# Second norm of a transformer block: two of the four additions of the gated output to x move from VectorE to GpSimd

## The diff under test

The gated products of the second half go to `xc` in on-chip memory (SBUF) instead of PSUM. Their two additions to `x_all` are made by GpSimd, behind its weight splits, and counted by a new semaphore `added`; TensorE's mean of the second half waits for it. The first half is as before. The later waits on `gated` are lower by 2, since two of its counts are gone.

```diff
@@ TensorE
                 if i == 0:
                     pe.wait_ge(gated, KC + 1)
                     keep_busy(GATED_MORE)
-                pe.wait_ge(gated, 2 * KC * (i + 1))
+                pe.wait_ge(*((added, KC) if i else (gated, 2 * KC)))
                 stat([x_all[:, c, half(i)] for c in range(KC)], mean(i)).then_inc(ln_pe, 1)
@@ VectorE
             for i in range(2):
                 for c in range(KC):
-                    STT(by_batch(gated_ps[:, c, half(i)]), by_batch(ps[:, YB, c * TOK + i * HALF:c * TOK + i * HALF + HALF]), col("out_b", c),
+                    STT(by_batch(xc[:, c, half(1)] if i else gated_ps[:, c, half(0)]), by_batch(ps[:, YB, c * TOK + i * HALF:c * TOK + i * HALF + HALF]), col("out_b", c),
                         ada_half(GATE1, c, i), Ad, M).then_inc(gated, 1)
-                for c in range(KC):
-                    dve.wait_ge(gated, 2 * KC * i + c + 1)
-                    TT(x_all[:, c, half(i)], x_all[:, c, half(i)], gated_ps[:, c, half(i)], Ad).then_inc(gated, 1)
+                if i == 0:
+                    for c in range(KC):
+                        dve.wait_ge(gated, c + 1)
+                        TT(x_all[:, c, half(0)], x_all[:, c, half(0)], gated_ps[:, c, half(0)], Ad).then_inc(gated, 1)
             ada_add(SCALE2)
             center(2)
@@ GpSimd
             for k in range(KC):
                 split(ih_hi[:, k, :], ih_lo[:, k, :], ih_raw[:, k, :], ihsp)
-            pool.wait_ge(gated, 8)
+            for c in range(KC):
+                pool.wait_ge(gated, 2 * KC + c + 1)
+                TT(x_all[:, c, half(1)], x_all[:, c, half(1)], xc[:, c, half(1)], Ad).then_inc(added, 1)
+            pool.wait_ge(added, KC)
             pool.wait_ge(xo_dn, 1)
```

More of the change, by code:

```diff
@@ L283, in build @@
             "first_hi", "first_v", "mod_pool", "gi_late", "brz_s"))
-        l_pe, l_dve, l_act, l_prep, rk_pe, rk_act, rk_dve, rk_pool, drv, last_row, mean_pe, centred, keys_pe, keys_act, rest_rows, beta_s, first_rows, gi_left, in_first, bh_s, wp_s, early_hi, early_lo, early_q, second_k, sq_s, brp_s = (sem(n) for n in (
+        l_pe, l_dve, l_act, l_prep, rk_pe, rk_act, rk_dve, rk_pool, drv, last_row, mean_pe, centred, keys_pe, keys_act, rest_rows, beta_s, first_rows, gi_left, in_first, bh_s, wp_s, early_hi, early_lo, early_q, second_k, added, sq_s, brp_s = (sem(n) for n in (
             "l_pe", "l_dve", "l_act", "l_prep", "rk_pe", "rk_act", "rk_dve", "rk_pool", "drv", "last_row", "mean_pe", "centred", "keys_pe",
-            "keys_act", "rest_rows", "beta_s", "first_rows", "gi_left", "in_first", "bh_s", "wp_s", "early_hi", "early_lo", "early_q", "second_k", "sq_s", "brp_s"))
+            "keys_act", "rest_rows", "beta_s", "first_rows", "gi_left", "in_first", "bh_s", "wp_s", "early_hi", "early_lo", "early_q", "second_k", "added", "sq_s", "brp_s"))
         def col(name, i):
@@ L847, in beside @@
                     block_product(key_ps, wk_sb, t - KEY_STEP, 0, KEY_BLOCKS).then_inc(keys_pe, 1)
-            pe.wait_ge(gated, 10)
+            pe.wait_ge(gated, 8)
             pe.wait_ge(eye_s, 3)
@@ L1541, in _ @@
             scaled_ffn(early)
-            dve.wait_ge(gated, 10)
+            dve.wait_ge(gated, 8)
             for c in range(KC):
@@ L1865, in _ @@
             for c in range(KC):
-                pool.wait_ge(gated, 11 + c)
+                pool.wait_ge(gated, 9 + c)
                 r = TT(xtb[:, late, c, :].rearrange("p t b -> p b t"), by_batch(ysc[:, c, :])[:, :, late], by_batch(xo[:, c, :])[:, :, late], Ad)
```

## What the kernel has to compute

```python
ada = (timestep_embed @ ada_w + ada_b)[:, None, :]
shift1, scale1, gate1, shift2, scale2, gate2 = jnp.split(ada, 6, axis=-1)
...
attn_out = attn_out @ out_w + out_b
x = x + gate1 * attn_out
x2 = _ln(x) * (1.0 + scale2) + shift2
h = jax.nn.gelu(x2 @ ffn_w1 + ffn_b1, approximate=False)
x = x + gate2 * (h @ ffn_w2 + ffn_b2)
```

## The kernel as it stood

| what | value |
|---|---|
| time, median of 3 (lowest to highest) | 278.9 us (278.54 to 279.07) |
| profiled execution, its own time | 278.56 us |
| its span on the slowest core (all cores) | 276.6 us (275.3 to 276.6) |
| busy, share of the span: PE | 96% |
| DVE | 82% |
| ACT | 43% |
| POOL | 52% |
| granted TensorE clock, lowest of the cores | 0.998 |

### Profiler output for the unedited kernel

The page is one execution under the profiler, slowest core; times in us unless marked ns, Lnnn a source line. Parts: engine busy times, 40 slices in busy tenths (PEclk is TensorE's granted clock), DMA queues, the critical chain, the costliest instruction groups (busy, mean ns, idle before and its releaser), DMA issues.

```text
span 276.6 us, 13436 instructions; the slowest of 8 cores (275.3 to 276.6 us)
## 1 busy us (share of the span) xinstructions
PE 264.7 (96%) x5332; PEld 222.2 (80%) x5332; DVE 226.6 (82%) x1361; ACT 119.7 (43%) x564; POOL 144.2 (52%) x403
## 2 busy tenths in 40 slices
PE   8999999999999999999997999999999999999996
PEld 7777797879889889999995777777777877777775
DVE  4769688876777665555548999999999999999996
ACT  3677673542774553343355332324232243222321
POOL 3637959999152655666540444444443434433332
PEclk9999999999999999999999999999999999999999
DMA  6988799620000000000000000000000000000000
GB/s 153 305 260 277 218 272 339 225 98 2 2 1 2 4 5 4 5 2 4 7 2 2 2 4 2 6 12 6 2 6 2 13 2 4 5 14 2 6 2 13
DMA packets 5439, 15.86 MB, mean 57 GB/s; under 512 B 1024, under 2 KB 1664, under 8 KB 5248
## 3 DMA queue, kind: packets, MB, share of 16 engines
q1 hardware_dynamic: 5088, 14.94, 17.8%
q10 hardware_dynamic: 288, 0.06, 0.1%
HBM read 14.74 MB, written 0.26 MB: 54 GB/s over the span
## 4 chain that ended last, share of the span: by engine, by line
PE 52%; DVE 41%; issue 3%; ACT 2%; DVEq 0%
PE ps L452 18%; PE ps L759 8%; DVE ps L1678 6%; PE ps L581 6%; PE ps L951 5%; DVE ps L1683 4%; DVE cubed L1692 4%; DVE th_h L1672 4%; DVE cubic L1688 3%; PE ps L557 3%; PE ps L768 2%; PE ps L459 2%; PE ps L576 2%; DVE s_p L1722 1%; DVE s_p L1734 1%
## 5 line engine op out<-in xcount | busy, mean ns | idle before, releaser
L581 PE MATMUL ps<-idle 128*128 128x128 bf16 x1016 | 86.0, 218 | 0.4 <-DVE s_bp L1628 0.2
L951 PEld LDWEIGHTS ps<-th_h,J_h 128*128 128x128 f16 x2048 | 61.7, 96 | 27.5 <-ACT th_h L1239 26.6
L951 PE MATMUL ps<-th_h,J_h 128*128 128x48 f16 (+1 forms) x2048 | 73.4, 176 | 5.4 <-ACT th_h L1239 0.8
L581 PEld LDWEIGHTS ps<-idle 128*128 128x128 bf16 x1016 | 58.6, 96 | 1.2 <-DVE s_bp L1628 0.4
L1239 ACT ACTIVATE th_h<-ps 128x16 f16<-128x16 f32 x127 | 23.5, 185 | 81.6 <-DVE ps L1678 81.6
L1692 DVE TENSOR_TENSOR_SCAN cubed<-cubic 128x64 f32<-128x64 f32 x128 | 36.7, 287 | 0.0
L1947 POOL TENSOR_TENSOR V__148<-Pp,Kt 128x64 f32<-128x64 f32 x32 | 10.2, 318 | 48.5 <-DVE Pp L1748 48.5
L759 PE MATMUL ps<-hp,hh_b 128*128 128x32 f16 (+2 forms) x768 | 32.1, 176 | 1.3 <-DVE hp L1578 0.6
L759 PEld LDWEIGHTS ps<-hp,hh_b 128*128 128x128 f16 x768 | 25.8, 96 | 4.3 <-DVE hp L1578 2.9
L1678 DVE SCALAR_TENSOR_TENSOR ps<-ps,cubed 128x16 f32<-128x16 f32 x127 | 23.5, 185 | 1.5 <-PE ps L951 0.2
L1683 DVE SCALAR_TENSOR_TENSOR ps<-ps,cubed 128x16 f32<-128x16 f32 x127 | 23.5, 185 | 0.0
(11 more groups left out here) (272 smaller groups left out, 645.5 us busy)
## 6 DMA issues: line engine op xcount, KB each, us to landing
raw<-qkv_w SPq DMA_DIRECT2D x6, 768.0 KB, 9.1
raw_wo<-out_w SPq DMA_DIRECT2D x4, 512.0 KB, 12.1
raw<-qkv_w SPq DMA_DIRECT2D x3, 512.0 KB, 8.3
f_raw<-ffn_w SPq DMA_DIRECT2D x2, 512.0 KB, 13.9
f_raw<-ffn_w SPq DMA_DIRECT2D x1, 1024.0 KB, 15.0
ada_sb<-ada_w SPq DMA_DIRECT2D x1, 768.0 KB, 15.0
hh<-w_hh SPq DMA_DIRECT2D x1, 768.0 KB, 16.0
ih_raw<-w_ih SPq DMA_DIRECT2D x1, 768.0 KB, 4.2
```

Of the source, the lines that this page charges most:

```text
L581: pe.matmul(ps[:, bank, 512 - P:512], idle[:, :], idle[:, :], start=False, stop=False, skip_group_check=True)
L951: return pe.matmul(copies(bank, c * B, many), J_h[:, w_, kk, c * P:c * P + P], repeated(th_h[:, k % 2, part, kk * B:kk * B + B], many), st ...
```

## Measured

Slower: a run takes 1.4% more time than it did.

The kernel after takes 283.49 us (median of 6 executions, 280.81 to 284.94) against 279.16 us (6 executions, 278.54 to 280.06) for the kernel before, run beside it: a ratio of 1.014, 95% interval 1.0105 to 1.0176. It is slower by 1.4%, far more than the forecast 279.5, and its executions lie up to 4 us apart where those of before lie within 1.6. The ratios of this document are estimated from executions in the faster of the chip's two states alone and are not the quotients of the medians (here that would be 1.0155).

What follows compares the result with a forecast made beforehand. The prediction took the second norm's chain of waits between VectorE and TensorE as the bound: 278.9 us plus about 0.55 us for the later second mean gives 279.45, predicted as 279.5 us, range 279.0 to 280.1.

Steps and rivals of the forecast that it cites:

- Where the change acts: Second norm, VectorE and TensorE handing work to each other, hidden by nothing else; slower by over 0.2% given chance 0.50.
- Additions of this size taking GpSimd 0.47 to 0.52 us each: Second-half additions on GpSimd: the pair should end near 70.00 to 70.05 us, 0.5 to 0.55 us later than VectorE's.
- The delay of about 0.55 us: Second norm: the later second mean, ending near 70.8 instead of 70.24 us, delays norm, first FFN product and the rest.
- The two small terms: Longer gaps between GpSimd and TensorE could add 0.1 us; a product written to on-chip memory could give back less.
- No term for the clock: TensorE waiting for the second mean: the sum held waits and operation times, and nothing for a change of clock.
- GpSimd being busy until 69.01 us: GpSimd's input-weight split ahead of the additions: ends at 69.01 us, just after the second half's first product is ready.
- The strongest counter-case: Second norm: GpSimd's additions take 0.35 us each and tie with VectorE's, earlier first half shortens squares and root: 278.7 us.

## Looking back

### Why the prediction was wrong, and what the main cause is

The main cause of the 1.4% is TensorE's clock. With the two additions on GpSimd, TensorE's mean of the second half waits for the end of GpSimd's queue of weight splits. When that queue ends late on a core, TensorE stands idle, and its granted clock can then fall to the lower level, 0.50, for some 6 to 10 us in the traces of two other kernels that have this wait. Three things show it:

- In the kernel after itself, the two executions whose slowest core kept a clock of 1.000 took 280.81 and 280.95 us, 0.6% above the 279.16 of before; the four with 0.982 or 0.988 took 282.91 to 284.94 us.
- With 20 matmuls on an unused tile in that gap and nothing else changed, the kernel takes 1.0041 of the time before (1.0029 to 1.0053) instead of 1.014 (1.0105 to 1.0176), and no core's clock is below 0.994. Each ratio is to the kernel before, run beside it, but the two were not taken beside each other. Together with the first point, 0.8 to 1.0% of the 1.4% is the clock.
- In a kernel with the queue made 1.78 us longer, two executions in which the slowest core began the mean at the same time, within 0.13 us, had spans of 283.4 us without such matmuls and 279.1 us with 30 of them.

No execution of the kernel after with a lower clock was traced. That the same wait stands ahead of its falls is inferred from these runs and from the traces of the kernels with the wait made longer or held.

Both parts are needed. The queue alone, with all additions left on VectorE and two of them held until it ends, gave a ratio of 1.0041 (1.0011 to 1.0071), the additions on GpSimd behind a queue without two 1.78 us split parts gave 1.001 (1.0001 to 1.002), and the two together 1.014.

The Trainium skill, page "TensorE: Matmul & The Clock Gate", section "What's actually happening", says that the throttled state is the default one and that activity releases it, with levels of 1.2 and 2.4 GHz. The traces agree: granted clocks of 0.50 and 1.00, with the fall during an idle stretch of 3.29 us or up to 1.5 us after one of 1.23 us, and in the pair above no fall once the stretch was filled.

Point by point:

- Where the change acts: that the second norm lies open on the critical path, and that the change was more likely to make the kernel slower than faster, was right.
- Additions of this size taking GpSimd 0.47 to 0.52 us each: the pair took 0.87 us, 0.43 each, a little less than forecast, against 0.48 for VectorE's pair. The Trainium skill, page "GPSIMD Engine Reference", section "Engine selection", calls GpSimd about 2x slower than VectorE for additions of two tensors; the traces agree: 0.87 / 0.48 = 1.8.
- The delay of about 0.55 us that "should pass on nearly whole": that it passes on was right. Where GpSimd is early, the second mean begins 0.29 us later after the first product (2.26 instead of 1.97 us), and the multiplication by the reciprocal root 0.17 us later (4.70 instead of 4.53); where GpSimd is late, these are 0.93 and 0.81 us. So 0.12 us is caught up in both cases. The size was off: 0.17 us on an early core, because GpSimd begins on the first product while VectorE makes the second, and 0.81 us on a late one.
- The two small terms, a longer gap between GpSimd and TensorE and a cheaper product in on-chip memory, came to nothing: the gap ahead of the mean is 0.04 us in both kernels, and the pair of products takes 0.60 us instead of 0.61.
- No term for the clock: this is the step that failed and that made the miss. The prediction added up waits, and what an idle TensorE brings stood in it at nothing, without a reason. The four executions with a fallen clock lie 2 to 4 us above the two others. The kernel before has matmuls on an unused tile at just this place, three of them behind the first addition, which should have been the hint.
- GpSimd being busy until 69.01 us, just after the first product is ready: this step failed too, and it opened the wait. It took the end of the queue from one core of one execution as if it were fixed. On the late cores the queue starts from the landing of a weight block and runs 30 us without a wait. In the profiled execution after, it ended at 71.03 us on the slowest core, 0.5 us behind both products, and was early on others. The kernel's time is that of its slowest core, so of eight such ends the last one counts. In the trace of before the eight cores already had ends from 66.4 to 69.0 us to be read.
- The strongest counter-case, a tie at 278.7 us with GpSimd early and additions of 0.35 us: with the shortened queue GpSimd was early on all eight cores of the trace, and still the norm was 0.17 us longer and the time 1.001 of before. That this kernel took 278.73 us is chance, as before took 278.3 beside it. In the change itself GpSimd is not early on every core.

It was also shown that the wait alone is enough for a fall of the clock, though not for most of the loss. With all four additions left on VectorE, and two of them only held until GpSimd's splits are done, three executions of ten took 281.6 to 284.13 us with a core at 0.982 or 0.988, while the others took 278.47 to 279.62.

Left open: the two executions after in which the slowest core had its full clock are still 1.7 us above before. In the traced one, 0.8 us is lateness in the norm and 1.4 us was there already at the first projection, behind a late transfer of x; no other trace shows that delay, and its further causes were not followed. The other one was not traced. The kernel before was run neither with the shortened queue nor with the added matmuls.

### What to carry to other kernels

An operation that moves to an engine with idle time gets that engine's queue with it: look on every core, not one, for when the queue ahead of it ends and what starts that queue, above all a DMA. A wait that opens on TensorE is to be priced twice, by its length and by the clock that may fall behind it; matmuls on an unused tile can fill such a wait. In the kernel with the longer queue TensorE still waited 1.08 us behind 1.84 us of them, so they delayed nothing on that core; where 1.28 us of them met a wait of 0.5 us, they made the norm 0.4 us longer. Here 1.28 us of them were worth about 2.8 us in all (1.0% of 279). And moving an engine's bulk work out of one place puts it beside other work: check which operations then run at the same time on VectorE and GpSimd.

### What the runs showed of the hardware that I had not expected

- The fall of the clock after an idle stretch is not certain. In one execution (all additions on VectorE, held back by the splits) core 0 was idle for 1.23 us and core 4 for 1.24 us; core 0 then ran at half clock until about 78 us and had a span of 280.1 us, and core 4 kept a mean clock of 1.000 and had 277.3 us. In the kernel with the additions ahead of the splits all eight cores were idle for 2.03 to 2.04 us, and five of them then lost the clock, for about 3 us, and three did not. Idle stretches of 2.1 to 3.3 us in the kernel with the longer queue were followed by half clock on all four cores that had them, and in the profiled execution after two cores with 1.12 and 1.14 us kept theirs.
- The clock cost more than the wait that led to it: 4.2 us behind an idle stretch of 3.29 us, with half clock from about 71 to 81 us.
- VectorE and GpSimd held each other up. With splits running beside the norm, four VectorE multiplications of tiles in on-chip memory took 2.69 us instead of 0.89, and two took 1.53 instead of 0.49; a pair of GpSimd's splits took 1.95 us instead of 1.79. The Trainium skill, page "SBUF — State Buffer", section "Who interferes with whom", says that a VectorE instruction with two inputs in SBUF contends with a GpSimd instruction that reads SBUF; both inputs were there, and the trace agrees. The four subtractions of the mean, with one input in PSUM, kept their length: two took 0.48 us there too.
